# Two issuing engines for the first piece of each weight chunk in a two-layer routed FFN kernel

**Profiler page.** The page is one execution under the profiler, slowest core; times in us unless marked ns, Lnnn a source line. Parts: engine busy times, 40 slices in busy tenths (PEclk is TensorE's granted clock), DMA queues, the critical chain, the costliest instruction groups (busy, mean ns, idle before and its releaser), DMA issues.

```text
span 88.7 us, 1709 instructions
## 1 busy us (share of the span) xinstructions
PE 84.8 (96%) x578; PEld 81.9 (92%) x578; DVE 54.0 (61%) x206; ACT 33.1 (37%) x94; POOL 24.3 (27%) x51
## 2 busy tenths in 40 slices
PE   6999999999999999999999999999999999999960
PEld 6969699999999999999999999999999999999950
DVE  0005899469355943348499377659549389548770
ACT  5073976964226621331343240316130405122110
POOL 7998003799960013504000200400200200000000
PEclk9999999999999999999999999999999999999999
DMA  2999999661461099900007403030003011000305
GB/s 34 326 336 377 401 400 372 190 216 63 116 141 38 0 272 235 179 10 4 0 0 172 183 7 118 0 118 0 0 0 126 0 54 68 4 0 0 118 34 202
DMA packets 7019, 10.90 MB, mean 123 GB/s; under 512 B 738, under 2 KB 4322, under 8 KB 7010
## 3 DMA queue, kind: packets, MB, share of 16 engines
q1 hardware_dynamic: 7010, 10.80, 38.5%
HBM read 7.70 MB, written 2.10 MB: 110 GB/s over the span
## 4 chain that ended last, share of the span: by engine, by line
PE 83%; DMA 7%; DVE 3%; SPq 1%; ACT 1%; issue 1%
PE acc L388 47%; PE layer L482 10%; DMA cat_w_n<-in_cat_w_dram 7%; PE layer L388 6%; PE bank_x_u L388 3%; PE layer L421 3%; PE acc L457 2%; PE acc L547 2%; DVE cat_w_s L835 1%; PE bank_gated L376 1%; PE layer L376 1%; PE bank_gated L421 1%; PE layer L381 1%; PE bank_x_u L430 1%; PE acc L553 1%; DVE y L1034 1%
## 5 line engine op out<-in xcount | busy, mean ns | idle before, releaser
L388 PE MATMUL acc<-m_b,x_t 128*128 128x408 f32 x84 | 17.7, 354 | 0.0
L388 PEld LDWEIGHTS acc<-m_b,x_t 128*128 128x128 f32 x84 | 15.1, 188 | 0.0
L388 PE MATMUL acc<-m_a,x_t 128*128 128x256 f32 x84 | 12.2, 284 | 0.0
L388 PEld LDWEIGHTS acc<-m_a,x_t 128*128 128x128 f32 x84 | 11.2, 189 | 0.1
L835 DVE TENSOR_TENSOR cat_w_s<-cat_w_n,cat_w_s 128x512 fp32r<-128x512 f32 (+2 forms) x9 | 5.9, 691 | 7.9 <-ACT cat_w_s L700 7.9
L482 PE MATMUL layer<-m,x_t 128*128 128x168 f32 x64 | 10.3, 306 | 0.0
L322 POOL CAST m_b<-lora_g 128x64 fp32r<-128x64 f32 x8 | 1.9, 238 | 28.9 <-PE acc L388 28.9
L482 PEld LDWEIGHTS layer<-m,x_t 128*128 128x128 f32 x64 | 9.4, 190 | 0.1
L700 ACT ACTIVATE x_t<-x_f 128x512 fp32r<-128x512 f32 x8 | 5.1, 632 | 8.4 <-DVE x_f L921 8.2
L388 PE MATMUL acc<-cat_w_s 128*128 128x392 f32 (+1 forms) x48 | 8.2, 316 | 0.0
L388 PEld LDWEIGHTS acc<-cat_w_s 128*128 128x128 f32 x48 | 7.3, 188 | 0.0
(11 more groups left out here) (114 smaller groups left out, 161.8 us busy)
## 6 DMA issues: line engine op xcount, KB each, us to landing
x_t<-in_x_turned_dram SPq DMA_DIRECT2D x4, 512.0 KB, 4.2
cat_w_n<-in_cat_w_dram SPq DMA_DIRECT2D x4, 452.0 KB, 5.4
out_dram<-y SPq DMA_DIRECT2D x7, 256.0 KB, 2.0
w_cat_n<-in_w_cat_dram SPq DMA_DIRECT2D x4, 340.5 KB, 8.0
g_stack<-g SPq DMA_DIRECT2D x3, 196.0 KB, 4.9
cat_w_n<-in_cat_w_dram SPq DMA_DIRECT2D x1, 512.0 KB, 8.9
lora_a_g<-in_lora_a_dram SPq DMA_DIRECT2D x8, 64.0 KB, 2.0
exp_b_n<-in_exp_b_dram SPq DMA_DIRECT2D x1, 512.0 KB, 8.1
```

The source lines that it names most:

```text
L388: last = pe.matmul(dst, left[a], right[b], start=start and n == 0, stop=stop and n == 2, skip_group_check=True)
```

**Starting point.**

| | us |
|---|---|
| time, median of 3 runs (lowest to highest) | 90.12 (89.85 to 90.43) |
| the profiled execution's own time | 90.52 |
| its span | 88.7 |
| TensorE busy | 84.8 (96% of the span) |
| VectorE busy | 54.0 (61%) |
| ScalarE busy | 33.1 (37%) |
| first piece of a chunk, from issue to landing, median | 5.4 |

**Task.**

```python
# layer 0: (weight and lora_B shared, lora_A by label), then the best 1 of 8 experts
x = x + _L0_ffn_ref(_L0_cond_ref(x, W0, bias0, A0, B0, label0), route0, A_e0, B_e0)
# layer 1: (W shared, lora_A and lora_B by label), then a base map plus the best 2 of 8 experts
x = x + _L1_ffn_ref(_L1_cond_ref(x, label1, W1, A1, B1), W_base, b_base, router1, A_e1, B_e1)

def _L1_ffn_ref(x, ...):
    logits = xf @ W_router.T
    ...                                  # softmax, best 2, weights that sum to 1
    h = jnp.einsum('nd,erd->ner', xf, A_stack) * combine[..., None]
    lora_out = jnp.einsum('ner,eor->no', h, B_stack) * SCALING
    return xf @ W_base.T + b_base + lora_out
```

**Patch.** The transfer of each first piece is cut into two of 64 rows. SyncE issues rows 0 to 63 where it issued the whole piece; ScalarE issues rows 64 to 127 of all four chunks ahead of its first rounding, with a semaphore for each chunk. TensorE's unsplit products and ScalarE's roundings wait for both.

```diff
--- before.py
+++ after.py
@@ -156,6 +156,7 @@
         w0_low_packed, w0_high_packed = (sem(n) for n in ("w0_low_packed", "w0_high_packed"))
         w0_cat0_in = [sem(f"w0_cat0_in_{k}") for k in range(KC)]
         cat1_w1_in = [sem(f"cat1_w1_in_{k}") for k in range(KC)]
+        cat1_w1_second_in = [sem(f"cat1_w1_second_in_{k}") for k in range(KC)]
         a0_gathered = [sem(f"a0_gathered_{p}") for p in range(PAIRS)]
         const_step, m0_copied, a0_placed, a1_high, a1_placed, zeroed = (
             sem(n) for n in ("const_step", "m0_copied", "a0_placed", "a1_high", "a1_placed", "zeroed"))
@@ -226,7 +227,7 @@
                 sp.dma_start(x_t[q % 2][:, :, :, :], x_turned[q]).then_inc(x_loaded[q % 2], 16)
 
             def load_cat1_w1(k):
-                sp.dma_start(cat1_w1_n[:, k, 0:NFIRST], cat1_w1[:, k, 0:NFIRST]).then_inc(cat1_w1_in[k], 16)
+                sp.dma_start(cat1_w1_n[0:P // 2, k, 0:NFIRST], cat1_w1[0:P // 2, k, 0:NFIRST]).then_inc(cat1_w1_in[k], 16)
 
             def named(row, a, b, most):
                 _, values = nc.values_load_multi_w_load_instructions(
@@ -438,6 +439,7 @@
                     a, b = BLOCKS[n]
                     if (k, n) in EXACT:
                         pe.wait_ge(cat1_w1_in[k], 16)
+                        pe.wait_ge(cat1_w1_second_in[k], 16)
                     else:
                         split.append((piece, n))
                         pe.wait_ge(cat1_w1_high, 2 * k + piece)
@@ -746,6 +748,7 @@
 
             def high_first(k, a, b):
                 act.wait_ge(cat1_w1_in[k], 16)
+                act.wait_ge(cat1_w1_second_in[k], 16)
                 copy(cat1_w1_s[HIGH][:, k, a:b], cat1_w1_n[:, k, a:b]).then_inc(cat1_w1_high, 1)
 
             def pack_w0(k):
@@ -753,6 +756,9 @@
                 copy(w0_packed[:, k, 0:KC // 2, :],
                      w0_cat0_n[:, k, 0:D].rearrange("p (d c) -> p c d", c=KC)[:, 0:KC // 2, :]).then_inc(w0_low_packed, 1)
 
+            for k in range(KC):
+                act.dma_start(cat1_w1_n[P // 2:P, k, 0:NFIRST], cat1_w1[P // 2:P, k, 0:NFIRST]
+                              ).then_inc(cat1_w1_second_in[k], 16)
             high_first(0, 0, NFIRST)
             for k in range(1, KC):
                 high_first(k, NB, NFIRST)
```

**Estimate beforehand.** The prediction took TensorE to bound the kernel from 10.31 us on, behind the third weight chunk's landing and rounding. It summed 0.25 us won and perhaps 0.05 us lost: 90.1 - 0.2 = 89.9 us, range 88.9 to 91.3 us.

**Effect.** The edit cost 2.6% of the run time.

| | before | changed |
|---|---|---|
| time, median (lowest to highest), us | 89.98 (89.65 to 90.43) | 92.35 (92.04 to 92.78) |
| the profiled execution's own time, us | 90.52 | 92.78 |
| its span, us | 88.7 | 91.0 |
| TensorE busy, us | 84.8 | 86.5 |

The ratio is 1.0263 (95% interval 1.0196 to 1.0331): slower by 2.4 us, outside the range of the prediction. Ratios are taken over fast runs alone, so one slow run of the kernel with even and odd rows (92.73 us) and one of the kernel before with its loads held back (97.5 us) count in the medians but not in the ratios.

A forecast was written before the change was run, and what follows sets the result against it.

The forecast's parts named there:

- the range of the prediction: Time of the whole kernel: 88.9 to 91.3 us, 8 times in 10, around a predicted 89.9 us.
- TensorE is bound by the moment it can go on with the third chunk, and what moves it moves the end as much.: From 10.31 us on the waits are nearly all TensorE work; whatever moves that moment moves the end by as much.
- No byte is removed and the engines are the same and busy, so only the start can change.: Loads: four chunks of 452 KB over the same DMA engines, 90% busy or more from 2.4 us; only the start gives.
- Two issuers win 0.25 us at the start.: First 0.8 us of traffic: half of a 0.5 us shortage won back, about 0.25 us earlier for every chunk.
- ScalarE's issues and a table load behind them cost next to nothing.: ScalarE before its first rounding: four issues, 1.6 us, and a late 1.28 us table load lose perhaps 0.05 us.
- The way to the slower side.: ScalarE's table load runs first, transfers leave at 2.02 us, every chunk 1.27 us later: 91.4 us; slower over 1%: 0.24.
- the sum: Whole kernel: 0.25 us won, perhaps 0.05 us lost, so 90.1 - 0.2 = 89.9 us.

**Why the prediction was wrong.**

**The main cause.** The weight chunks are complete later, and TensorE, which takes them in order, waits for them. The first was there 0.9 us later (multiplied from 5.29 instead of 4.41 us), the second 2.1 us later (rounded from 8.06 instead of 5.98 us), and TensorE began on the third chunk's remainders 2.6 us later; the end moved by 2.4 us, since nearly all that follows is TensorE's own work. With TensorE brought to full rate before any load, in both kernels, the split transfers still cost 2.68 us (99.3 against 96.62 us). So late chunks by themselves can cost as much as was lost. In that pair the second chunk came 2.99 us later, more than the 2.1 us here, so it doesn't give their share in the 2.4 us.

**Why the chunks are late: the rate.** Each half of a chunk, 64 neighbouring rows, travels at a lower rate than a whole chunk while it moves alone. From 4 to 5 us ScalarE's queue moved nearly alone: the DMA engines were 97% busy with it and delivered 232 GB/s in all, against 369 GB/s for whole chunks in the same microsecond of the kernel before. Where the two queues moved together, from 6.5 to 7.5 us, it was 336 GB/s. What decides is the choice of rows. With even rows for SyncE and odd rows for ScalarE, as many rows and transfers from the same two issuers, the rate from 3.6 to 6.0 us was 348 GB/s instead of 234. With both halves of neighbouring rows issued by SyncE alone it stayed low (154 to 217 GB/s in the low stretches) and the kernel took 92.56 us. The Trainium skill, in "SBUF — State Buffer", section "Door 1: The DMA port swizzle", says that the rate of a transfer depends on how many of SBUF's 16 ports its partitions reach, and that partitions 0 to 63 reach only the eight even ones and 64 to 127 only the eight odd ones. The trace agrees in direction: 232 of 369 GB/s is 0.63, not quite as low as half. That ports are the mechanism is the word of the Trainium skill; the runs show only that the rows decide.

**Why the chunks are late: two halves.** The rate is not all of it. With even and odd rows, at 348 GB/s, the second chunk was still 1.2 us late and the kernel took 91.68 us, 0.7 us less than with neighbouring rows. A chunk is complete with its later half, and the halves of the second chunk landed apart: ScalarE's at about 6.1 us and SyncE's at 8.0 us in the changed kernel, 4.9 and 7.2 us with even and odd rows, where the whole chunk had landed at 6.0 us. SyncE had issued its half at 2.15 us, behind ScalarE's half of the third chunk (1.97 us). That this order is what held the half back is argued from these times; no run changed it with the rate kept.

**Step by step.**

- *TensorE is bound by the moment it can go on with the third chunk, and what moves it moves the end as much.* Nearly right: 2.6 us there, 2.4 us at the end.
- *No byte is removed and the engines are the same and busy, so only the start can change.* This is the step that failed: it took for granted that the later traffic keeps its rate and that a chunk in two halves is complete as early as a whole one. The bytes and engines were the same, but from 3.6 to 6.0 us they came at 234 GB/s instead of 356, and the second chunk was complete 2.1 us later. A busy share of 90% or more said nothing about it: the engines were as busy at 232 GB/s as at 369.
- *Two issuers win 0.25 us at the start.* Wrong in sign. The traffic began a slice of 0.4 us later. An issue of 64 rows took 0.59 us instead of 0.39 us for 128 rows, which is half of that, and SyncE reached its second chunk at 2.15 us instead of 1.56.
- *ScalarE's issues and a table load behind them cost next to nothing.* Right, though the four issues took 2.50 us and not the estimated 1.6: the load ran from 4.33 to 5.61 us, and ScalarE still idled 1.48 us before the second chunk.
- *The way to the slower side.* The prediction priced it, at 91.4 us, by a table load that runs ahead of the issues, which didn't happen: ScalarE issued at 0.74 us. It added in a sentence that half-chunks of a lower rate would do the same. That was a part of what happened, and it had no price of its own.
- *What the sum left out.* TensorE's rate. In the changed kernel it worked at half rate until about 9.9 us, after 0.76 us of idleness ahead of the late first chunk; before, it was at full rate from about 4.5 us. TensorE multiplies zeros ahead of the first chunk; two of these products fewer in the kernel before, with no transfer late, cost 1.6 us in this way (91.6 against 89.99 us). The two costs don't add: much of the slow work on the first chunk fits into the wait for the second. In the profiled execution the second chunk's rounded part was there at about 8.7 us and TensorE was free at about 9.2 us, so the late chunks account for most of the 2.6 us and the half rate for the rest, an estimated 0.9 us (0.5 us until TensorE is free, and 0.4 us for the products behind that, which took 1.49 instead of 1.05 us).

**What stays open.** The kernel with even and odd rows took 91.68 us and not 90. Its first chunk landed nearly on time and its second about 1.2 us late, and TensorE ran at half rate until about 6.8 us in the one profiled execution; how its remaining 1.7 us divide was not measured, and its runs spread from 90.91 to 92.73 us. In the changed kernel the rate stayed low even a little beyond the halves: from 9.6 to 10.4 us SyncE's queue moved 174 GB/s, though by then it had come to the layer-0 weights, in chunks of 128 rows (its packets there are of 2.7 KB, the length of their rows); no run shows why. Filling TensorE's idle time in the changed kernel with more products of zeros gave 92.45 us and decided nothing, because the zeros themselves, at half rate, held TensorE for a microsecond past the first landing.

**What to carry to other kernels.**

Before a transfer is cut by rows, ask which partitions each part writes: neighbouring halves of 64 rows moved at 232 GB/s, while one moved nearly alone, where alternate rows, cut as finely, moved at about 350. Ask also when the later part lands, for a chunk is complete only then: at 7.2 us even with alternate rows, and at 6.0 us uncut. Read the rate and the time of a packet next to the busy share of the DMA engines, for a slow path keeps them just as busy. Where the first loads feed TensorE, a landing that slips can also open a gap in which TensorE's full rate comes later, so look at the length of single products after such a gap.

**What was not expected of the hardware.**

- Issuing a transfer of 64 rows took longer than one of 128 rows of the same length: 0.57 to 0.60 us for the first two against 0.39 us, also with SyncE as the only issuer.
- The granted clock read 1.00 while products took twice their time (a step with 392 columns every 0.65 us instead of 0.32 us); only the length of single instructions shows it.
- With TensorE at work without a break from 0.78 us, full rate came at about 4.5 us in one execution (the kernel before) and at about 6.8 us in another (even and odd rows). With a break ahead of the first chunk it came at about 8.8 us (six products of zeros) and 9.9 us (the changed kernel). Once at full rate, an idle stretch of 1.23 us didn't lower it. What fixes the moment was not measured.
